# Next batch's queries a step ahead, memory turns woven with the weighted sum, squares, sums and setup in another order, 143 expert tiles and written-out gathers in a cross-attention and mixture-of-experts kernel

## The chip, the cores and the metric

The kernel runs on one core of a Trainium2 chip. The metric is the device time of one execution in microseconds (us). A core has the engines TensorE (PE in the rows; PEld is its weight load), VectorE (DVE), ScalarE (ACT), GpSimd (POOL) and SyncE (SP), each with its own instruction stream; they wait for one another by semaphores.

## The reference

Sixteen batches of 512 rows of width 256 attend to 1601 context rows; of each row's scores only the 32 largest count. Then each row goes to 2 of 16 experts and a shared expert.

```python
q = query @ Wq.T + bq
k = mem_state @ Wk.T + bk
v = mem_state @ Wv.T + bv
scores = jnp.einsum('btd,bsd->bts', q, k) * scale
vals, idx = jax.lax.top_k(scores, top_k)
scores = masked.at[b_ix, t_ix, idx].set(vals)
attn = jax.nn.softmax(scores, axis=-1)
...
x = x + _L0_xattn_ref(_layernorm(x, axis=-1), ctx_1024, 32, ...)
x = x + _L0_ffn_ref(_layernorm(x, axis=-1), ...)
```

The second part computes `silu(xf @ wg) * (xf @ wu) @ wd` for the two chosen experts, weighted by their softmax probabilities, and adds the same form for the shared weights.

## The kernel before

**Attention stage.** The 8192 rows are 64 tiles of 128 rows, four to a batch. One `step(t, b, j, par)` exists for each engine; `walk` runs it over t, with j = 0 to 3 the tile within the batch (the text calls it step 0 to step 3) and pairs of batches as a loop's body on every engine but TensorE, whose stream is written out. In step t:

- TensorE makes the scores of tile t (L1340, 16 matmuls into scoreP, from qT and memT), turns the probabilities of tile t-2 (L1439), projects tile t-3 into outP, and weighs the memory with tile t-2's probabilities (`weigh`, L1445: two halves of 13 chunks).
- ScalarE copies the scores to SBUF (L884, L887), copies turned probabilities (L915), and takes two exponentials of tile t-1 (`exp_score` L932, `exp_rest` L923 and L926).
- VectorE finds the 32 largest of tile t: four rounds of MAX8 (L1163, L1183) and MATCH_REPLACE8 (L1177, L1188, L1142); it also adds tile t-3's projection to the residual (L1093).
- GpSimd subtracts the exponentials of what was not chosen (`mask`, L634, in two pieces) and scatters rows to the experts' lists in DRAM (L626).

Once per batch there is preparation for the next: sums and squares for the layer norm (ScalarE, `sums1` L831, `squares1` L842), its reciprocal root (GpSimd, `rstd_of_squares`, L574 to L580), `normed1` (L813), turning xn (L1397), the queries (`query`, L1340 with xnT and Aqk; copied by `copy_qT`, L802), turning the memory (`turn_mem`, L1390, eight turns through the two banks of turnP; copied by `copy_memT`, L792), and a constant per row (GpSimd, L591 to L606). A turn waits until the bank of two turns ago has been copied. Before, sums stand in step 3, squares in step 0, normed1 at the end of step 1, the turns of xn in step 2, and queries and memory turns in step 3, since qT has one buffer and is read by the scores up to step 3. At the end of step 3 ScalarE copies attT (L977) and makes `normed2` (L821). At its start, the kernel makes Aqk, bias columns, wide biases (L1069 to L1071) and w_row before the first scores.

**Expert stage.** The routed rows are cut into MT tiles of 128 (each expert's list padded to whole tiles); every tile is turned (L1595), multiplied by its expert's weights and stored to `expert_out`. `ewalk` runs the first BODY = 24 tiles written out, then a loop.

**Shared stage.** For each batch TensorE makes the shared expert's products, VectorE adds them (`add_shared`, L1295), GpSimd gathers each row's two expert rows from DRAM (L769) and VectorE adds them with their gates (`add_up`, L1310); SP stores the result.

```python
with pool.Fori(0, NT // (2 * TPB)) as p:
    for h in range(2):
        pool.wait_ge(s_gidx, p * 2 + h + 1)
```

Of the kernel before, what the change touches and what calls it, by code (L numbers as in the profile page):

```python
# [5 lines left out]
P = 128  # L6
# [12 lines left out]
TPB = 4  # L19
# [30 lines left out]
def xattn_moe_kernel(nc, x, ctx_1024, Wq, bq, Wk, bk, Wv, bv, Wo, bo, Wr, Wg, Wu, Wd, Sg, Su, Sd, out):  # L50
# [15 lines left out]
    MT = 2 * NT + E  # L66
    RING = 8
    BODY = 3 * RING
    assert MT % BODY == 0
# [24 lines left out]
    MEM_BEHIND = (0, 1), (2, 3, 4, 5, 6, 7)  # L94
# [8 lines left out]
    with ExitStack() as ctx:  # L103
# [99 lines left out]
        SETUP_COPIES, SETUP_FIRST = 7, 5  # L203
# [46 lines left out]
        staged = xn[:].rearrange("p (q c) f -> p q (c f)", q=2).rearrange("p q (c f) -> p q c f", c=DC)  # L250
        flat_probT = probT[:].rearrange("p c n -> p (c n)")
# [19 lines left out]
        s_setup_c = sem("setup_copied")  # L271
        s_scored = sem("scores_in_psum")
# [99 lines left out]
        def ewalk(eng, step):  # L372

            for i in range(BODY):
                step(i, i)
            with eng.Fori(1, MT // BODY) as p:
                for r in range(BODY):
                    step(p * BODY + r, r)
            for i in range(MT, MT + 6):
                step(i, i % BODY)  # L380
# [23 lines left out]
        def _(sp):  # L404
# [102 lines left out]
            with sp.Fori(1, MT // RING) as p:  # L507
                for r in range(RING):

                    sp.wait_ge(s_eturn, p * RING + (r + 1 - RING))  # L510
                    load_rows(p * RING + r, r)

# [15 lines left out]
            for tile in range(NT - TPB, NT):  # L528
                sp.wait_ge(s_final, 2 * tile + 2)
                sp.dma_start(out_t[:, tile:tile + 1, :], res[:, tile:tile + 1, :]).then_inc(s_out, 16)  # L530
# [4 lines left out]
        def _(pool):  # L535
# [73 lines left out]
            pool.wait_ge(s_setup_c, SETUP_FIRST)  # L609
# [97 lines left out]
            def step(t, b, j, par):  # L707
                if isinstance(t, int) and t >= NT:
                    return drain(t - NT)
                if live(t, 2, NT):  # L710
                    mask(t, j)
                if j == 0 and live(b, 3, B):
# [6 lines left out]
                if j == 1 and live(b, -1, B):  # L719
                    if since(b, 1):  # L720
                        rstd_of_squares(b + 1)
                    else:
                        rstd_of(meanvar, rstd, neg_mean_rstd, s_ln, 4 * TPB, s_lnp, LNK)
# [31 lines left out]
            with pool.Fori(1, MT // RING) as p:  # L755
                for r in range(RING):
                    stage(p * RING + r, r % 2)


            for r in range(RING):  # L760
                pool.wait_ge(s_ystore[r], MT // RING * 16)
            with pool.Fori(0, NT // (2 * TPB)) as p:
                for h in range(2):

                    pool.wait_ge(s_gidx, p * 2 + h + 1)
                    pool.sem_inc(s_held["pool"], 1)
                    for r in range(TPB):
                        for k in range(2):
                            nc.gpsimd.indirect_dma_start(  # L769
                                out=gath[:, h * TPB + r, k, :], out_offset=None, in_=expert_out[:, :],  # L770
                                in_offset=bass.IndirectOffsetOnAxis(ap=gidx[:, h, r, k:k + 1], axis=0)).then_inc(s_gath[h * TPB + r], 16)
# [3 lines left out]
        def _(act):  # L775
# [24 lines left out]
            def copy_qT(c):  # L800
                src = take()
                nc.scalar.activation(qT[:, c, :], src[:], ACT.Identity, scale=SCALE,  # L802
# [50 lines left out]
            nc.scalar.activation(rowc0[:], pvP[:, 16:17], ACT.Copy, scale=SCALE).then_inc(s_setup_c, 1)  # L853
            act.wait_ge(s_setup_p, 4)
            nc.scalar.activation(w_row[:], outP[:, D:2 * D], ACT.Copy).then_inc(s_setup_c, 1)
            nc.scalar.activation(WoT_sb, scoreP[:, 512:1024].rearrange("p (c n) -> p c n", c=DC), ACT.Copy).then_inc(s_setup_c, 1)
# [7 lines left out]
            act.wait_ge(s_setup_c, SETUP_FIRST)  # L864
# [4 lines left out]
            for c in range(DC):  # L869
                copy_qT(c)  # L870
# [3 lines left out]
            def step(t, b, j, par):  # L874
# [19 lines left out]
                def beside(i):  # L894
# [11 lines left out]
                    if j == 2 and i in (1, 2) and live(b, -1, B):  # L906
# [764 lines left out]
```

## Time and profile before

| what | value |
|---|---|
| median of 3 runs | 1533.53 us (1530.01 to 1533.58) |
| profiled execution, its own time | 1532.53 us |
| its span, first to last instruction | 1530.8 us |
| granted TensorE clock, mean | 0.981 |
| attention stage, first VectorE tile to the last tile's start | 32.55 to 1059.06 us |
| expert stage, first to last gate and up products | 1126.83 to 1352.38 us |
| gathers, first to last issue | 1358.03 to 1523.64 us |
| TensorE busy | 1457.7 us |
| VectorE busy | 1231.7 us |

A busy time is the sum of the instructions' intervals on an engine. Matmul intervals overlap by some tenths of a microsecond, so the spacing of starts says more than the busy time. "Idle before" in the timeline is what an engine stood still ahead of an instruction, with what ended it; "issue" means that the profile shows nothing it waited for.

### The profile page before, as it was taken

Reading aid. Unit: us, or ns where it says so; the run is one execution under the profiler, and the core shown is the slowest. Engines: PE = TensorE matmul, PEld = TensorE weight load, DVE = VectorE, ACT = ScalarE, POOL = GpSimd, SP = SyncE. Lnnn points to the kernel's source line nnn. Section 1 sums busy time; section 2 is a strip of 40 time slices with the busy share of each in tenths; the row PEclk is TensorE's granted clock in tenths of the full one; section 3 lists DMA queues with packets and bytes.
Section 4 is the critical chain, followed back from the end, with each engine's and each line's share of the span. In section 5 each row is a group of like instructions: output and inputs, shape, how many; then the busy total and the mean of one; then the engine's idle time right before and its main releaser. Section 6 shows DMA issues by size and latency. Waiting matters only on the chain.

```text
span 1530.8 us, 31253 instructions
## 1 busy us (share of the span) xinstructions
PE 1457.7 (95%) x8853; PEld 1166.5 (76%) x8853; DVE 1231.7 (80%) x1933; ACT 876.1 (57%) x1815; POOL 820.9 (54%) x1193
## 2 busy tenths in 40 slices
PE   7799999999999999999999999998669999999997
PEld 4577878787787877878777787887659999965664
DVE  2999999999999999999999999999443333347777
ACT  3566676767667676666767767664336565531110
POOL 3325355556455565555556455564754444457776
PEclk9999999999999999999999999999779999999999
DMA  6001202112031111302112030111665555536665
GB/s 189 1 1 44 71 11 89 49 51 87 14 99 42 58 57 43 99 16 85 48 52 78 23 99 29 58 42 56 193 202 178 173 169 169 169 124 206 201 199 168
DMA packets 116224, 143.18 MB, mean 94 GB/s; under 512 B 10807, under 2 KB 103790, under 8 KB 116078
## 3 DMA queue, kind: packets, MB, share of 16 engines
q1 hardware_dynamic: 81838, 87.86, 18.6%
q0 software_dynamic: 12352, 33.59, 6.9%
q10 hardware_dynamic: 21888, 19.93, 3.9%
q8 instruction: 74, 1.21, 0.4%
q14 instruction: 72, 0.59, 0.1%
HBM read 86.81 MB, written 54.53 MB: 92 GB/s over the span
## 4 chain that ended last, share of the span: by engine, by line
PE 61%; issue 20%; DVE 14%; ACT 2%; POOL 1%; DMA 1%; SPq 1%; DVEq 1%; POOLq 0%; ACTq 0%
PE scoreP L1340 26%; PE pvP L1445 12%; PE outP L1340 6%; PE turnP L1340 5%; DVE work L1177 4%; PE pvP L1340 4%; PE turnP L1390 3%; DVE work L1188 3%; DVE best L1183 2%; PE turnP L1439 2%; PE turnP L1595 2%; DVE work L1142 2%; PE turnP L1397 1%; ACT memT L792 1%; ACT work L887 1%
## 5 line engine op out<-in xcount | busy, mean ns | idle before, releaser
L1445 PE MATMUL pvP<-probT,mem 128*128 128x128 f32 (+1 forms) x3328 | 427.8, 277 | 0.2
L1445 PEld LDWEIGHTS pvP<-probT,mem 128*128 128x128 f32 (+1 forms) x3328 | 404.7, 193 | 5.4 <-issue 2.0
L1183 DVE MAX8 best<-work 128x8 f32<-128x1601 f32 x192 | 350.1, 1823 | 14.2 <-DVE work L1177 5.3
L1340 PE MATMUL scoreP<-memT,qT 128*128 128x512 f32 (+1 forms) x1024 | 356.0, 500 | 0.8 <-ACT work L887 0.8
L634 POOL TENSOR_TENSOR work<-work 128x1024 f32<-128x1024 f32 (+1 forms) x128 | 220.2, 1741 | 225.9 <-ACT work L926 224.3
L1340 PEld LDWEIGHTS scoreP<-memT,qT 128*128 128x128 f32 x1024 | 188.9, 189 | 145.4 <-issue 123.2
L1188 DVE MATCH_REPLACE8 work<-best,work 128x1601 f32<-128x1601 f32 x128 | 231.8, 1811 | 0.8 <-issue 0.8
L915 ACT ACTIVATE probT<-turnP 128x512 f32<-128x512 f32 (+1 forms) x256 | 124.7, 514 | 101.5 <-PE turnP L1439 101.5
L1340 PEld LDWEIGHTS scoreP<-qT,xn 128*128 128x128 f32 x1152 | 152.4, 194 | 9.5 <-ACT qT L1010 1.8
L1340 PE MATMUL scoreP<-qT,xn 128*128 128x128 f32 x1152 | 153.9, 277 | 0.4
L1268 DVE SCALAR_TENSOR_TENSOR xnT<-xnT,scoreP 128x128 f32<-128x128 f32 x144 | 41.5, 288 | 138.3 <-ACT xnT L1006 138.3
L769 POOL DMA_INDIRECT work<-expert_out,gidx x128 | 126.0, 985 | 47.9 <-issue 46.8
L626 POOL DMA_INDIRECT expert_in<-xn,slot_i x128 | 126.1, 985 | 47.4 <-issue 32.4
L1163 DVE MAX8 best<-work 128x8 f32<-128x1601 f32 x64 | 116.0, 1812 | 37.0 <-ACT work L887 36.6
L1439 PE MATMUL turnP<-ident,work 128*128 128x128 f32 (+1 forms) x832 | 124.8, 277 | 11.6 <-issue 7.6
L884 ACT ACTIVATE work<-scoreP,rowc 128x1024 f32<-128x1024 f32 x64 | 71.3, 1114 | 99.2 <-PE scoreP L1340 92.9
L748 POOL COPY xn<-work 128x256 f32 x144 | 59.8, 415 | 121.0 <-issue 82.9
L1439 PEld LDWEIGHTS turnP<-ident,work 128*128 128x128 f32 (+1 forms) x832 | 100.7, 143 | 22.1 <-issue 8.1
L1142 DVE MATCH_REPLACE8 work<-best,work 128x1601 f32<-128x1601 f32 x64 | 115.9, 1811 | 0.0
L1177 DVE MATCH_REPLACE8 work<-best,work 128x1601 f32<-128x1601 f32 x64 | 115.9, 1811 | 0.0
L1340 PE MATMUL scoreP<-memT,Sgu_sb 128*128 128x512 f32 x256 | 112.5, 592 | 0.0
L926 ACT ACTIVATE work<-work,negmax 128x1601 f32<-128x1601 f32 x64 | 103.6, 1619 | 10.8 <-DVE work L1142 10.8
(175 smaller groups left out, 2165.7 us busy)
## 6 DMA issues: line engine op xcount, KB each, us to landing
mem<-in_ctx_dram SPq DMA_DIRECT2D x16, 1536.0 KB
mem<-expert_in SPq DMA_DIRECT2D x144, 128.0 KB, 2.1
expert_out<-work ACTq DMA_DIRECT2D x144, 128.0 KB, 1.8
res<-in_x_dram SPq DMA_DIRECT2D x16, 512.0 KB, 4.3
kept<-xn2T SPq DMA_DIRECT2D x16, 512.0 KB, 3.0
memT<-kept SPq DMA_DIRECT2D x16, 512.0 KB, 3.7
out_dram<-res SPq DMA_DIRECT2D x15, 512.0 KB, 3.3
expert_in<-xn,slot_i POOLq DMA_INDIRECT x128, 2.4
```

The source lines that it names most:

```text
L626: nc.gpsimd.indirect_dma_start(out=expert_in[:, :], out_offset=bass.IndirectOffsetOnAxis(ap=slot_i[:, q, n, k:k + 1], axis=0), in_=xn2[:, ...
L634: nc.gpsimd.tensor_tensor(prob[:, a:z], prob[:, a:z], rest[:, j % 2, a:z], ALU.subtract).then_inc(s_masked, 1)
L769: nc.gpsimd.indirect_dma_start(out=gath[:, h * TPB + r, k, :], out_offset=None, in_=expert_out[:, :], in_offset=bass.IndirectOffsetOnAxis( ...
L915: nc.scalar.activation(probT[0:r, g[0]:g[-1] + 1, :], src[0:r, 0:len(g) * P].rearrange("p (c n) -> p c n", n=P), ACT.Copy).then_inc(s_turn ...
L1142: nc.vector.match_replace(rest[:, q, :], best[:, q, 8 * ROUNDS - 8:8 * ROUNDS], rest[:, q, :], GONE).then_inc(s_last, 1)
L1163: nc.vector.max(best[:, q, 0:8], score[:, q, :]).then_inc(s_topk, 1)
L1177: nc.vector.match_replace(rest[:, q, :], best[:, q, 0:8], score[:, q, :], GONE).then_inc(s_topk, 1)
L1183: nc.vector.max(b8, rest[:, q, :]).then_inc(s_topk, 1)
L1188: nc.vector.match_replace(rest[:, q, :], b8, rest[:, q, :], GONE).then_inc(s_topk, 1)
L1340: mm = pe.matmul(to, lhsT, rhs, start=(n == 0), stop=(n == len(terms) - 1))
L1439: mm = pe.transpose(to[0:rows(c), n * P:(n + 1) * P], prob[:, c * P:c * P + rows(c)], ident[:])
L1445: mm = pe.matmul(pvP[:, h * P:(h + 1) * P], mem[0:rows(c), mq, c, h * P:(h + 1) * P], probT[0:rows(c), c, :], start=(c == 0), stop=(c == S ...
```

## The change

- qT gets a second buffer, `hid` (used later by the shared stage): `qTs = [qT, hid]`, by batch parity. The queries for the next batch are made in step 2, one before and one after half of the second half's weighing; xn is turned in step 1, normed1 is at the end of step 0, rstd at the start of GpSimd's step 0.
- sums stand in step 2; of the squares two tiles stand in step 3 and two in step 0.
- In step 3 the eight memory turns are woven with the weighing by the counts WOVEN; ScalarE copies all eight before `exp_rest`.
- In the setup the bias columns' products no longer wait for the wide biases; rowc0's product goes to outP; WoT is copied by VectorE; the count that row constants wait for is 4.
- MT is 2 NT + E - 1 = 143; the loops over tiles end with written-out tiles (ScalarE and VectorE from 120 on, SP and GpSimd from 136 on).
- The gathers are written out for 16 batches; in the last batch `add_up` of three tiles stands before `add_shared`, and SP waits for s_shared too.

```diff
-    MT = 2 * NT + E
+    MT = 2 * NT + E - 1
-    MEM_BEHIND = (0, 1), (2, 3, 4, 5, 6, 7)
+    WOVEN = (2, 2, 2, 2, 1, 2, 1, 0)
-        SETUP_COPIES, SETUP_FIRST = 7, 5
+        SETUP_COPIES, SETUP_ROWS = 6, 4
+        qTs = [qT, hid]
...
# GpSimd
+                if j == 0 and live(b, -1, B):
+                    if since(b, 1):
+                        rstd_of_squares(b + 1)
...
-                if j == 1 and live(b, -1, B):
-                    if since(b, 1):
-                        rstd_of_squares(b + 1)
...
-            with pool.Fori(0, NT // (2 * TPB)) as p:
-                for h in range(2):
+            for b in range(B):
+                h = b % 2
+                pool.wait_ge(s_gidx, b + 1)
...
# ScalarE
-                    if j == 2 and i in (1, 2) and live(b, -1, B):
+                    if j == 1 and i in (1, 2) and live(b, -1, B):
                         copy_xnT(i - 1)
...
+                if j == 2 and live(b, -2, B):
+                    sums1(b + 2, (0, 1))
                 if j == 3 and live(b, -2, B):
-                    sums1(b + 2, (0, 1))
-                if j == 0 and live(b, -1, B) and since(b, 1):
-                    squares1(b + 1, (0, 1))
+                    squares1(b + 2, (0, 1))
+                if j == 0 and since(b, 1) and live(b, -1, B):
+                    squares1(b + 1, (2, 3))
...
+                if j == 2 and live(b, -1, B):
+                    copy_qT(0, (par + 1) % 2)
                 if j != 3 and not last_exp:
                     exp_rest()
+                if j == 2 and live(b, -1, B):
+                    copy_qT(1, (par + 1) % 2)
...
                 if j == 3:
-                    for i in range(DC):
-                        if live(b, -1, B):
-                            copy_qT(i)
-                            for m in MEM_BEHIND[i]:
-                                copy_memT((par + 1) % 2, m)
-                        if i == 0:
-                            exp_rest()
+                    if live(b, -1, B):
+                        for m in range(MEM_TURNS):
+                            copy_memT((par + 1) % 2, m)
+                    exp_rest()
...
-                if j == 1 and live(b, -1, B):
+                if j == 0 and live(b, -1, B):
                     normed1(b + 1)
...
# VectorE
+            dve.wait_ge(s_setup_p, 2)
+            nc.vector.tensor_copy(WoT_sb, scoreP[:, 512:1024].rearrange("p (c n) -> p c n", c=DC)).then_inc(s_wot, 1)
...
+                if isinstance(b, int) and b == B:
+                    add_up(B - 1, (q + 1) % 2, range(TPB - 1))
+                    dve.wait_ge(s_final, 2 * NT - 2)
+                    add_shared(B - 1)
+                    dve.wait_ge(s_shared, B * DC)
+                    add_up(B - 1, (q + 1) % 2, (TPB - 1,))
+                    return
...
# TensorE
-            pe.wait_ge(s_wide, 3 * DC)
             for c in range(DC):
-                product(pvP[:, c:c + 1], ...)
-            product(pvP[:, 16:17], ...).then_inc(s_setup_p, 1)
+                mm = product(pvP[:, c:c + 1], ...)
+            mm.then_inc(s_setup_p, 1)
+            pe.wait_ge(s_wide, 2 * DC)
+            product(outP[:, 16:17], ...)
...
                 done = 0
+                if j == 2 and live(b, -1, B):
+                    query(0)
+                    if live(t, 2, NT):
+                        weigh(1, range(SC // 2), mq)
+                        done = SC // 2
+                    query(1)
                 if j == 3 and live(b, -1, B):
-                    for i in range(DC):
-                        query(i)
-                        for m in MEM_BEHIND[i]:
-                            turn_mem(b + 1, (par + 1) % 2, m)
-                            if done < SC - 2:
-                                weigh(1, range(done, done + 2), mq)
-                                done += 2
+                    for m in range(MEM_TURNS):
+                        turn_mem(b + 1, (par + 1) % 2, m)
+                        if WOVEN[m]:
+                            weigh(1, range(done, done + WOVEN[m]), mq)
+                            done += WOVEN[m]
```

On TensorE, the end of step 3 before: from the last of the first half's weighing (pvP) to the next batch's scores. The two queries (xnT, Aqk) stand among the memory turns (ident, mem).

```order
L1445 MATMUL pvP<-probT,mem 128x128 x5
L1340 MATMUL turnP<-xnT,Aqk 128x512 x2
L1390 MATMUL turnP<-ident,mem 128x128 x4
L1445 MATMUL pvP<-probT,mem 128x128 x2
...
L1340 MATMUL turnP<-xnT,Aqk 128x512 x2
...
L1390 MATMUL turnP<-ident,mem 128x65 x2
L1445 MATMUL pvP<-probT,mem 128x128
L1340 MATMUL scoreP<-memT,qT 128x512 x4
```

The same engine in the changed kernel, the end of step 2 and, after the scores, the end of step 3.

```order
L1469 MATMUL pvP<-probT,mem 128x128 x5
L1360 MATMUL turnP<-xnT,Aqk 128x512 x2
L1469 MATMUL pvP<-probT,mem 128x128 x6
L1360 MATMUL turnP<-xnT,Aqk 128x512 x2
L1469 MATMUL pvP<-probT,mem 128x128 x7
...
L1413 MATMUL turnP<-ident,mem 128x65
L1469 MATMUL pvP<-probT,mem 128x128
L1413 MATMUL turnP<-ident,mem 128x65
L1469 MATMUL pvP<-probT,mem 128x128
L1360 MATMUL scoreP<-memT,qT 128x512 x4
```

The queries have moved to step 2, and a chunk stands between the two short turns of 65 rows.

On ScalarE, the end of step 3 before, from `exp_score` (L932) on:

```order
L932 ACTIVATE work<-work,negmax 128x1601
L802 ACTIVATE qT<-turnP,a_bias 128x512
L792 ACTIVATE memT<-turnP 128x512 x2
L923 ACTIVATE best_exp,best_sum<-best,negmax 128x32
L926 ACTIVATE work<-work,negmax 128x1601
L802 ACTIVATE qT<-turnP,a_bias 128x512
L792 ACTIVATE memT<-turnP 128x512 x4
L792 ACTIVATE memT<-turnP 128x65 x2
L977 ACTIVATE attT<-pvP 128x256
```

and in the changed kernel:

```order
L941 ACTIVATE work<-work,negmax 128x1601
L802 ACTIVATE memT<-turnP 128x512 x6
L802 ACTIVATE memT<-turnP 128x65 x2
L932 ACTIVATE best_exp,best_sum<-best,negmax 128x32
L935 ACTIVATE work<-work,negmax 128x1601
L989 ACTIVATE attT<-pvP 128x256
```

`exp_rest` (L932 and L935 now) follows all memory copies, and the query copies are gone from this step.

## Rows read from the trace of the kernel before

**Rows 1.** Window of one batch: length, PE, PEld, DVE, ACT, POOL busy, PEclk, DMA share, GB/s.

```profile
742.00:807.70 65.70, 65.00 (x412) 52.26 (x411) 62.80 (x85) 45.32 (x87) 36.12 (x48) 1.00 0.18 58
```

**Rows 2.** VectorE's timeline: start, duration, instruction, idle before with its releaser.

```profile
158.34 1.83 DVE L1163 MAX8 best<-work 128x8 f32<-128x1601 f32 x1 [1.32 <-ACT work L887]
...
748.78 1.83 DVE L1163 MAX8 best<-work 128x8 f32<-128x1601 f32 x1 [1.50 <-ACT work L887]
...
780.75 1.81 DVE L1163 MAX8 best<-work 128x8 f32<-128x1601 f32 x1
...
790.93 1.83 DVE L1183 MAX8 best<-work 128x8 f32<-128x1601 f32 x1 [0.44 <-DVE work L1188]
...
814.76 1.83 DVE L1163 MAX8 best<-work 128x8 f32<-128x1601 f32 x1 [1.83 <-ACT work L887]
...
1010.67 1.83 DVE L1163 MAX8 best<-work 128x8 f32<-128x1601 f32 x1 [1.15 <-ACT work L887]
```

**Rows 3.** Table of waits: us in total, times, longest.

```profile
DVE best L1163 <- ACT work L887: 36.6, 16, 15.3
```

**Rows 4.** TensorE's timeline over one batch and the next one's start.

```profile
741.92 5.55 PE L1340 MATMUL scoreP<-memT,qT 128*128 128x512 f32 x16
...
758.11 5.55 PE L1340 MATMUL scoreP<-memT,qT 128*128 128x512 f32 x16
...
771.58 5.55 PE L1340 MATMUL scoreP<-memT,qT 128*128 128x512 f32 x16
...
786.32 5.60 PE L1340 MATMUL scoreP<-memT,qT 128*128 128x512 f32 x16
...
793.29 1.10 PE L1340 MATMUL outP<-Cvo,attT 128*128 128x256 f32 x4 [0.49 <-DVE res L1093]
...
797.67 1.88 PE L1340 MATMUL turnP<-xnT,Aqk 128*128 128x512 f32 x4
799.39 0.60 PE L1390 MATMUL turnP<-ident,mem 128*128 128x128 f32 x4
799.83 0.61 PE L1445 MATMUL pvP<-probT,mem 128*128 128x128 f32 x4
...
807.18 0.28 PE L1390 MATMUL turnP<-ident,mem 65*128 65x65 f32 x1 [0.18 <-ACT memT L792]
...
807.57 5.55 PE L1340 MATMUL scoreP<-memT,qT 128*128 128x512 f32 x16
812.96 1.04 PE L1439 MATMUL turnP<-ident,work 128*128 128x128 f32 x8
```

**Rows 5.** ScalarE's timeline: step 1's start, and from step 3's exponentials on.

```profile
761.90 1.11 ACT L884 ACTIVATE work<-scoreP,rowc 128x1024 f32<-128x1024 f32 x1 [1.69 <-PE scoreP L1340]
...
801.52 0.31 ACT L923 ACTIVATE best_exp<-best,negmax 128x32 f32<-128x32 f32 x1
...
807.50 0.23 ACT L792 ACTIVATE memT<-turnP 128x65 f32<-128x65 f32 x1 [0.23 <-PE turnP L1390]
...
812.47 1.12 ACT L884 ACTIVATE work<-scoreP,rowc 128x1024 f32<-128x1024 f32 x1 [1.13 <-issue]
```

**Rows 6.** GpSimd: the mask's first piece (count, busy us, mean ns), and its timeline.

```profile
L634 POOL TENSOR_TENSOR work<-work 128x1024 f32<-128x1024 f32 x64 | 139.3, 2176 | 225.9 <-ACT work L926 224.3 <-issue 0.8
...
759.04 3.16 POOL L634 TENSOR_TENSOR work<-work 128x1024 f32<-128x1024 f32 x2 [5.59 <-ACT work L926]
```

**Rows 7.** TensorE's timeline in the setup, products with the biases.

```profile
12.46 1.47 PE L1340 MATMUL pvP<-bcols,work 128*128 128x1 f32 x12 [1.14 <-DVE work L1071]
```

**Rows 8.** Window in the expert stage, columns as in rows 1 (matmul instructions in brackets).

```profile
1160.00:1200.00 40.00, 39.94 (x307) 37.90 (x306) 14.86 (x52) 24.16 (x77) 18.84 (x52) 1.00 0.61 179
```

**Rows 9.** Gathers: their group (idle before, releasers), then GpSimd's and VectorE's timelines.

```profile
L769 POOL DMA_INDIRECT work<-expert_out,gidx x128 | 126.0, 985 | 47.9 <-issue 46.8 <-DVE gidx L1299 1.1
...
1505.80 0.95 POOL L769 DMA_INDIRECT work<-expert_out,gidx  x1 [1.86 <-issue]
...
1527.66 1.01 DVE L1310 SCALAR_TENSOR_TENSOR res<-work,gates,res 128x256 f32<-128x256 f32 x2 [1.81 <-DMA work<-expert_out,gidx]
```

More of the change, by code:

```diff
@@ L378, in ewalk @@
                     step(p * BODY + r, r)
-            for i in range(MT, MT + 6):
+            for i in range(MT // BODY * BODY, MT + 6):
                 step(i, i % BODY)
@@ L511, in _ @@
                     load_rows(p * RING + r, r)
+            for i in range(MT // RING * RING, MT):
+                sp.wait_ge(s_eturn, i + 1 - RING)
+                load_rows(i, i % RING)
             def finish(b, q):
@@ L529, in _ @@
                 sp.wait_ge(s_final, 2 * tile + 2)
+                sp.wait_ge(s_shared, B * DC - DC + tile % TPB // 2 + 1)
                 sp.dma_start(out_t[:, tile:tile + 1, :], res[:, tile:tile + 1, :]).then_inc(s_out, 16)
@@ L757, in _ @@
                     stage(p * RING + r, r % 2)
+            for i in range(MT // RING * RING, MT):
+                stage(i, i % 2)
             for r in range(RING):
-                pool.wait_ge(s_ystore[r], MT // RING * 16)
-            with pool.Fori(0, NT // (2 * TPB)) as p:
-                for h in range(2):
[L765 to L771, printed above, removed]
+                pool.wait_ge(s_ystore[r], len(range(r, MT, RING)) * 16)
+            for b in range(B):
+                h = b % 2
+                pool.wait_ge(s_gidx, b + 1)
+                pool.sem_inc(s_held["pool"], 1)
+                for r in range(TPB):
+                    for k in range(2):
+                        nc.gpsimd.indirect_dma_start(
+                            out=gath[:, h * TPB + r, k, :], out_offset=None, in_=expert_out[:, :],
+                            in_offset=bass.IndirectOffsetOnAxis(ap=gidx[:, h, r, k:k + 1], axis=0)).then_inc(s_gath[h * TPB + r], 16)
         @block.scalar
@@ L1067, in _ @@
             dve.wait_ge(s_bcol, 2)
-            for c in range(DC):
-                nc.vector.tensor_scalar(bq_wide[:, c, :], ones[:], bcols[:, 0, c:c + 1], None, ALU.mult).then_inc(s_wide, 1)
-                nc.vector.tensor_scalar(bk_wide[:, c, :], ones[:], bcols[:, 1, c:c + 1], None, ALU.mult).then_inc(s_wide, 1)
-                nc.vector.tensor_scalar(bv_wide[:, c, :], ones[:], bcols[:, 2, c:c + 1], None, ALU.mult).then_inc(s_wide, 1)
+            for n, wide in ((0, bq_wide), (1, bk_wide), (2, bv_wide)):
+                for c in range(DC):
+                    nc.vector.tensor_scalar(wide[:, c, :], ones[:], bcols[:, n, c:c + 1], None, ALU.mult).then_inc(s_wide, 1)
+            dve.wait_ge(s_setup_p, 2)
+            nc.vector.tensor_copy(WoT_sb, scoreP[:, 512:1024].rearrange("p (c n) -> p c n", c=DC)).then_inc(s_wot, 1)
             for half in range(2):
@@ L1299, in indices, with add_up @@
                 nc.vector.tensor_copy(gidx[:, h, :, :], yrow_i[:, bass.ds(b * TPB, TPB), :]).then_inc(s_gidx, 1)
-            def add_up(b, h):
-                dve.wait_ge(s_shared, b * DC + DC)
-                for r in range(TPB):
+            def add_up(b, h, tiles=range(TPB)):
+                if not (isinstance(b, int) and b == B - 1):
+                    dve.wait_ge(s_shared, b * DC + DC)
+                for r in tiles:
                     tile = b * TPB + r
@@ L1483, in beside @@
                             mm.then_inc(s_turn, 1)
[L1484 removed]
+                    if j == 1 and i in (1, 2) and live(b, -1, B):
                         if i == 1:
```

35 lines of the change are left out of this document (17 added, 18 removed).

## The prediction

> **What bounds the kernel now.** I read the page's busy times first (table above): TensorE is busy for 1457.7 us of 1530.8 and VectorE nearly all of the attention stage, so the question is where each waits for the other. A window of one batch shows both near full, 65.0 and 62.8 us of 65.7 [rows 1]. Then come the timelines, since the stage repeats itself.
>
> VectorE's batch starts are the clock of the attention stage: from 158.34 to 1010.67 us are 13 batches, 65.56 us each [rows 2]. The batch that starts at 748.78 is followed by one at 814.76 after 1.83 us of waiting for the scores, so VectorE itself needs 64.15. The reader is to see the 0.44 us before 790.93 too: other such gaps are 0.15, or none, and this one stands in every second batch, so its mean need is 64.0 us. The table of waits sums it: 36.6 us in 16 waits, the first of 15.3 in the setup [rows 3]; 21.3 us stand at batch boundaries.
>
> TensorE's scores of steps 0 to 3 start at 741.92, 758.11, 771.58 and 786.32, the next batch's at 807.57 [rows 4]. So its steps take 16.19, 13.47, 14.74 and 21.25 us, where VectorE's are all near 16. In the short steps TensorE runs ahead until it must wait for VectorE's residual (0.49 us before 793.29); in the long one VectorE runs dry. **The steps are uneven, and the waits come from that.** Step 3 must hold step 1's 13.47 (the same tile work), two queries of 1.72 (797.67 to 799.39) and 26 memory turns at 0.44 per four (799.39 to 799.83), 2.86: 19.77 us. It takes 21.25. TensorE needs 64.17 us for a batch and loses 1.48: 0.49 and its latency at the residual, 0.18 before the last turn (807.18), the rest between turns and ScalarE's copies.
>
> **Queries a step ahead.** Two queries go from step 3 to step 2 and eight transposes of xn (0.87) from step 2 to step 1. The steps become 16.19, 14.34, 17.31 and 16.33. Against 16 us per tile TensorE then drifts over 1.7 us, where it was 5.2. How much drift fits? A tile starts on VectorE 6.9 us after its scores start (741.92 to 748.78). The residual wait bound where TensorE started step 3 only 5.6 us after VectorE's step 2 (786.32, 780.75); with the wait, 6.2 is the least. 16 less both leaves 2.9 us. So 5.2 didn't fit and 1.7 does: the residual wait goes, and VectorE waits only for what TensorE's sum exceeds its own. Late next is TensorE itself.
>
> **Memory turns woven.** The new counts put a chunk between the two short turns, where there was none. A turn with its chunks takes 0.89 us, more than ScalarE's copy, so copies hide; I leave 0.15 us a batch.
>
> **What ScalarE pays.** The last exponential of step 3 stood between copies; it now follows all eight. The last copy ends 0.16 us after TensorE's next scores start (807.50 plus 0.23, against 807.57), the two exponentials take 0.31 and 1.62 [rows 5], so they end at +2.1. GpSimd's first mask piece takes 2.18 [rows 6]: +4.4, and TensorE turns it at +5.4 (812.96). That is a cover of 1.0 us; without it TensorE waits at once. Then follow attT and normed2, to about +4.4, where the same stood at +3.8. In every second batch ScalarE then stands 1.13 us on issue (before 812.47), at the end of its loop's body. There the score copies end near +7.1 and the first probT copy near +7.8, where TensorE wants it at +7.1: 0.7 us lost, 0.35 a batch.
>
> Sums, squares and normed1 trade places at equal work. At the end of step 0 ScalarE gets 0.97 us more, out of the 1.69 it idles before 761.90 [rows 5]. GpSimd's four operations for rstd (about 1.9 us with their gaps) move ahead of the scatters of step 0. Those ended at 753.45 (759.04 less 5.59 idle, rows 6) and would end near 758.3, as rstd waits for squares that end near 750.3; the mask starts at 759.04. Cover 0.7 us, and 2.3 more until TensorE asks. I cost it at nothing.
>
> So a batch takes 64.17 + 0.15 + 0.35 = 64.67 us. Thirteen give 13 x (65.56 - 64.67) = **11.6 us**. The first boundary's wait (1.3, rows 2) goes, as batch 1 starts with little to weigh, and the spare drift, 2.9 less 1.7, is a lead of 1.2 that the first batches use up before VectorE waits. Together **14.1**. The bounds: all 21.3 go (VectorE alone), or only 7 (half).
>
> **Setup.** TensorE idles 1.14 us before the column products until the sixth wide bias [rows 7]. Now these start once bcols is copied, some 1.3 us earlier, and four wide biases are enough for the rest, ready by then. **1.3 us** off the first scores; bounds 0 and 2. The copy of WoT goes to VectorE, which then waits for x.
>
> **Expert tiles.** 307 matmul instructions in 40 us at 12 a tile make 1.56 us [rows 8]. One tile of 144 goes: **1.5 us**. Steps 120 to 142 do the same work written out as in the loop.
>
> **Gathers.** The end is GpSimd's chain of 128 indirect DMAs (table above), then VectorE's last two adds at 1527.66 [rows 9]. Writing it out leaves the 0.99 and 0.30 us of each. It could remove the gap of 1.86 before 1505.80, at the start of the loop's last turn, so the bounds are 0 and 1.56. I take **0**: the group's 47.9 us of idle time are some 125 gaps of 0.30, 7.1 before the first, 0.8 for indices and this one, so that the loop's other turns cost nothing. The Trainium skill, "Runtime: NRT & Kernel Launch", section "Instruction fetch mechanics", says that a taken branch to a page outside the window stalls on its fetch; by it the written-out form is the cheaper, and the sum 1.56 lower. The trace agrees at ScalarE's loop end, not at most turns of this loop.
> The last batch's first adds now stand beside the last gathers, ahead of add_shared. The wait of 1.81 before 1527.66 shows that only the last gather counts; nothing is costed. The skill's "SBUF — State Buffer", section on who interferes with whom, states that a VectorE instruction with two SBUF inputs and a GpSimd one that reads SBUF exclude each other; this speaks against the edit, and by it the last gathers, and the sum, could come some tenths later. SP's added wait for s_shared is met before the last add.
>
> **Sum.** 14.1 + 1.3 + 1.5 = 16.9 off the profiled execution's 1532.5: 1515.6. That execution is 1.0 below the median of the runs, so some **1516** for a median.
>
> **Rivals.**
> - *VectorE becomes the bound*: all boundary waits go, and the gather's gap: 1533.5 - 21.3 - 1.3 - 1.5 - 1.6 = 1508. For it: VectorE's 64.0 is close to TensorE's 64.17. Against: TensorE's small gaps. 0.10.
> - *TensorE is full already.* Busy shows 65.0 of 65.7 us [rows 1], so only 0.7 a batch is to be had: 15 x 0.7 + 2.8 gives 1520. For it: the row. Against: matmul intervals overlap, and starts show 1.48 lost. 0.14.
> - *GpSimd's step 0 overflows*: scatters behind rstd push the mask 0.5 us past its 3.0 of cover: 15 x 0.5 on 1516, 1523.5. 0.07.
> - *Slower: the exponentials behind eight copies.* Place: TensorE's first turn of probabilities in step 0. If they end over 1.0 us later than placed, TensorE waits in each of 15 batches; from 2.2 us on, 15 x 1.2 eats the gain. At 2.6 it is 1516 + 15 x 1.6 = 1540. For it: the thin cover. Against: the copies' pace is TensorE's own. 0.05.
> - *It doesn't do what it says*: step 2 with 17.3 us is the long one now, and the boundary wait moves there. Half of the 14.1 goes: 1523. 0.04.
>
> My forecast has 0.60, with a range of its own of 1511 to 1520. The range of 1508 to 1524 reaches to the terms' bounds and the milder rivals. 0.3% is 4.6 us, about what a measurement of this kernel can tell from no change. Faster by more 0.93, within it 0.03, slower by more 0.04.
>
> **What would show it.** VectorE's batch spacing near 64.7 and its waits for scores under 8 us beyond the first; TensorE's steps near 16.2, 14.3, 17.3 and 16.5; no residual wait in step 3; the first VectorE tile near 31.2; the expert stage 1.5 shorter; gathers still 165.6 us. A spacing over 65.3, or TensorE waiting for the mask in step 0, would make it wrong.

## The result, and the profile after

The changed kernel takes **1509.62 us** (median of 4 runs, 1509.16 to 1510.58), the one before beside it 1532.51 (4 runs, 1530.01 to 1533.58): a ratio of 0.9854, with an interval of 0.9837 to 0.9871. The profiled execution took 1510.58 us with a span of 1508.9, 21.9 us less than the span before.

VectorE's timeline, the starts of the first tile and of four batches (to be read beside [rows 2]):

```profile
30.20 1.83 DVE L1174 MAX8 best<-work 128x8 f32<-128x1601 f32 x1 [13.12 <-ACT work L896]
...
153.97 1.80 DVE L1174 MAX8 best<-work 128x8 f32<-128x1601 f32 x1
...
604.71 1.82 DVE L1174 MAX8 best<-work 128x8 f32<-128x1601 f32 x1
...
670.21 1.83 DVE L1174 MAX8 best<-work 128x8 f32<-128x1601 f32 x1 [1.72 <-issue]
...
990.91 1.82 DVE L1174 MAX8 best<-work 128x8 f32<-128x1601 f32 x1
```

Thirteen batches from 153.97 to 990.91 take 64.38 us each, where they took 65.56. Nearly all waits for scores are gone. In their place stand four idle times put down to issue, such as the 1.72 before 670.21, each where VectorE's loop over two batches branches back (run h below takes the branches away). The table of waits, us in total, times, longest, has both kinds [rows 3]:

```profile
DVE best L1174 <- ACT work L896: 13.7, 3, 13.1
DVE best L1174 <- issue: 7.2, 4, 1.9
```

TensorE's timeline from one step 3 to the next [rows 4] gives steps of 16.50, 16.19, 14.34 and 17.30 us, 64.33 for the batch, without a wait before the last turn of memory. From the third batch on these lengths recur to 0.1 us in 11 of 13 batches; in two, step 2 is 0.5 and 0.7 longer.

```profile
709.44 5.60 PE L1360 MATMUL scoreP<-memT,qT 128*128 128x512 f32 x16
...
725.55 0.28 PE L1413 MATMUL turnP<-ident,mem 65*128 65x65 f32 x1
...
725.94 5.55 PE L1360 MATMUL scoreP<-memT,hid 128*128 128x512 f32 x16
731.32 1.03 PE L1463 MATMUL turnP<-ident,work 128*128 128x128 f32 x8
...
742.13 5.55 PE L1360 MATMUL scoreP<-memT,hid 128*128 128x512 f32 x16
...
756.47 5.55 PE L1360 MATMUL scoreP<-memT,hid 128*128 128x512 f32 x16
...
773.77 0.65 PE L1360 MATMUL scoreP<-memT,hid 128*128 128x512 f32 x1
```

ScalarE's timeline from the last copy of memory on, then GpSimd's in the same step 0:

```profile
725.86 0.23 ACT L802 ACTIVATE memT<-turnP 128x65 f32<-128x65 f32 x1 [0.23 <-PE turnP L1413]
725.98 0.31 ACT L932 ACTIVATE best_exp<-best,negmax 128x32 f32<-128x32 f32 x1
...
726.29 1.62 ACT L935 ACTIVATE work<-work,negmax 128x1601 f32<-128x1601 f32 x1
...
730.03 1.10 ACT L893 ACTIVATE work<-scoreP,rowc 128x1024 f32<-128x1024 f32 x1
```

```profile
728.21 3.73 POOL L642 TENSOR_TENSOR work<-work 128x1024 f32<-128x1024 f32 x2
734.29 0.20 POOL L582 TENSOR_TENSOR rstd<-squares,eps_sum 128x4 f32<-128x4 f32 x1 [2.35 <-ACT passed_by L852]
...
743.06 3.15 POOL L642 TENSOR_TENSOR work<-work 128x1024 f32<-128x1024 f32 x2 [0.84 <-ACT work L935]
```

The exponentials end 2.0 us after TensorE's scores start, the first mask piece (which starts at +2.27 here and takes 2.18 us, [rows 6]) near +4.45, and TensorE turns it at +5.38: 0.9 us later, without a wait. The next mask piece starts 0.84 us after the last scatter, so GpSimd's longer queue stays under its cover. ScalarE shows none of the issue gap that stood at its loop's end [rows 5], here or at any other batch of the stage.

Where the 21.9 us come from: the first VectorE tile starts 2.35 us sooner (32.55 to 30.20), the last batch 19.76 sooner (1010.67 to 990.91), so 17.4 lie between; the first gather is 21.01 sooner (1358.03 to 1337.02), another 1.25 in the expert part; the gathers' chain takes 165.75 us where it took 165.61; and from the last gather's issue to the end are 6.1 us where there were 7.2.

### The profile page after: what moved, and what is told of

The parts are those of the page before. It is cut to its first block, busy times and chain, and to the rows that moved or that the text cites. A ratio compares the mean times of both kernels' runs of the same rounds, so it can differ in the third digit from the quotient of the medians.

```text
span 1508.9 us, 31033 instructions
## 1 busy us (share of the span) xinstructions
PE 1447.2 (96%) x8841; PEld 1165.4 (77%) x8841; DVE 1230.4 (82%) x1932; ACT 875.6 (58%) x1811; POOL 821.0 (54%) x1191
## 4 chain that ended last, share of the span: by engine, by line
PE 77%; issue 11%; DVE 8%; POOL 1%; DMA 1%; SPq 1%; ACT 1%; DVEq 0%; POOLq 0%; ACTq 0%
PE scoreP L1360 33%; PE pvP L1469 19%; PE outP L1360 7%; PE turnP L1360 5%; PE turnP L1463 4%; PE pvP L1360 4%; PE turnP L1413 2%; DVE work L1188 2%; PE turnP L1623 2%; DVE best L1194 2%; DVE work L1199 2%; PE turnP L1420 1%; DVE work L1153 1%; POOL work L779 1%; POOL expert_in L634 1%
## 5 line engine op out<-in xcount | busy, mean ns | idle before, releaser
L1469 PE MATMUL pvP<-probT,mem 128*128 128x128 f32 (+1 forms) x3328 | 434.4, 277 | 0.0
L1469 PEld LDWEIGHTS pvP<-probT,mem 128*128 128x128 f32 (+1 forms) x3328 | 411.5, 193 | 18.5 <-issue 14.7
L1360 PE MATMUL scoreP<-memT,qT 128*128 128x289 f32 (+1 forms) x512 | 178.1, 500 | 0.5 <-ACT work L896 0.5
L1360 PE MATMUL scoreP<-memT,hid 128*128 128x289 f32 (+1 forms) x512 | 177.9, 499 | 0.0
L1360 PEld LDWEIGHTS scoreP<-memT,qT 128*128 128x128 f32 x512 | 94.2, 189 | 73.1 <-issue 61.9
L1360 PEld LDWEIGHTS scoreP<-memT,hid 128*128 128x128 f32 x512 | 94.3, 189 | 72.0 <-issue 61.5
L1463 PEld LDWEIGHTS turnP<-ident,work 128*128 128x128 f32 (+1 forms) x832 | 100.7, 143 | 20.3 <-issue 6.2
```

Of the source, the lines that this page charges most:

```text
L1360: mm = pe.matmul(to, lhsT, rhs, start=(n == 0), stop=(n == len(terms) - 1))
L1463: mm = pe.transpose(to[0:rows(c), n * P:(n + 1) * P], prob[:, c * P:c * P + rows(c)], ident[:])
L1469: mm = pe.matmul(pvP[:, h * P:(h + 1) * P], mem[0:rows(c), mq, c, h * P:(h + 1) * P], probT[0:rows(c), c, :], start=(c == 0), stop=(c == S ...
```

## The experiments

All ran beside the kernel before, whose medians in the three sets were 1532.02, 1532.06 and 1532.04 us.

### The pieces of the attention's change

**a. The changed kernel with the old weave and the exponential in its old place.**

```diff
-    WOVEN = (2, 2, 2, 2, 1, 2, 1, 0)
+    WOVEN = (2, 2, 2, 2, 2, 2, 0, 0)
...
-                        for m in range(MEM_TURNS):
+                        for m in range(2):
                             copy_memT((par + 1) % 2, m)
                     exp_rest()
+                    if live(b, -1, B):
+                        for m in range(2, MEM_TURNS):
+                            copy_memT((par + 1) % 2, m)
```

> The changed kernel with two edits taken back: the memory turns woven as before (two chunks behind each of the first six turns, none between the two short ones), and the last exponential of step 3 after the second memory copy instead of after all eight. Theory (the queries a step ahead even out TensorE's steps, and that is the gain): step 3 of TensorE grows from 16.50 to some 16.7 to 16.9 us, the batch from 64.33 to 64.5 to 64.7, the whole by 3 to 5 us, to some 1513. Rival (the weave carries the gain): the batch goes back to over 65.2 us and the time over 1522.

Measured: 1526.6 us, ratio 0.9965 (0.9951 to 0.9979). From the third batch on the steps are 16.19, 14.35, 17.30 and 17.72, 65.56 together, no shorter than before. The forecast of 1513 missed: queries a step ahead alone give next to nothing a batch. Beside c (below), which has the new setup on the old order, they give less than nothing: there a batch takes 65.29 on VectorE, and the time is 1525.87. Its waits:

```profile
DVE best L1177 <- ACT work L896: 34.2, 15, 13.0
...
PE turnP L1416 <- ACT memT L802: 16.9, 31, 2.6
```

So VectorE waits for scores as before, and TensorE for ScalarE's copies, in a step that no longer has queries.

**b. The kernel before with the weave alone**: both queries, then the eight turns with the new counts, the exponential behind all copies.

```diff
                     for i in range(DC):
                         query(i)
-                        for m in MEM_BEHIND[i]:
-                            turn_mem(b + 1, (par + 1) % 2, m)
+                    for m in range(MEM_TURNS):
+                        turn_mem(b + 1, (par + 1) % 2, m)
...
+                    if live(b, -1, B):
+                        for i in range(DC):
+                            copy_qT(i)
+                        for m in range(MEM_TURNS):
+                            copy_memT((par + 1) % 2, m)
+                    exp_rest()
```

> The kernel before with the new weave alone: in step 3 both queries first, then the eight memory turns with the new counts, and the last exponential after all copies. Theory (uneven steps): step 3 stays above 20.5 us, VectorE still waits at the batch boundaries, and the batch moves from 65.6 by 0 to -0.4 us, the whole to 1527 to 1533. The exponential ends later by then, behind two query copies too, so the mask may be late: up to +0.5 us a batch instead. Rival (the weave carries the gain): the batch falls below 64.8 us and the time below 1521.

Measured: 1536.82 us, ratio 1.0034 (1.0021 to 1.0047), so slower by 4.8 us: over the 1527 to 1533 of its theory, and within the half microsecond a batch that it named for a late exponential. Step 3 falls from 21.0 and 21.25 in turn to 20.3 and 20.9 us, step 0 grows from 16.19 to 16.82, and to 18.1 to 18.3 where ScalarE's loop branches back, since ScalarE's issue gap now falls into the queue behind the late exponential. TensorE waits there for the copy of the probabilities:

```profile
PE pvP L1444 <- ACT probT L915: 9.9, 13, 1.8
```

and in ScalarE's timeline, behind such a step 3:

```profile
418.69 1.11 ACT L884 ACTIVATE work<-scoreP,rowc 128x1024 f32<-128x1024 f32 x1 [1.27 <-issue]
```

Queries alone give nothing (a), weave and exponential alone cost (b), and together they give over 1 us a batch. The next two take a's edit apart.

**l. The changed kernel with only the exponential in its old place** (the second part of a's diff).

> The changed kernel with step 3's exponential back between the second and the third copy of turned memory (the table of woven counts stays the new one). With both old, TensorE's batch was 65.56 us, not 64.33, with one wait of 0.78 us and one of 0.18 for a copy in step 3. Theory A (the place of the exponential does it): the 1.9 us of exponentials stand in front of six copies, the fifth turn waits 0.7 to 0.8 us, step 3 lasts 17.6 to 17.8 us, a batch 65.4 to 65.6, and the time is 1524 to 1527 us. Theory B (the counts of the weave do it): step 3 stays at 16.5 to 16.7 us, a batch at 64.3 to 64.6, and the time is 1509 to 1513 us.

Measured: 1523.06 us, ratio 0.9945 (0.9931 to 0.9958). Step 3 takes 17.50 us and a batch 65.33 from the fourth batch on: **1.00 us** for the place, with a wait of 0.78 as theory A has it and a time 1 us under its range. TensorE's timeline in a step 3:

```profile
730.84 0.61 PE L1472 MATMUL pvP<-probT,mem 128*128 128x128 f32 x4
732.23 0.66 PE L1416 MATMUL turnP<-ident,mem 128*128 128x128 f32 x4 [0.78 <-ACT memT L802]
```

The fifth turn waits because ScalarE's two exponentials stand ahead of the third copy:

```profile
729.76 0.31 ACT L932 ACTIVATE best_exp<-best,negmax 128x32 f32<-128x32 f32 x1
...
730.07 1.62 ACT L935 ACTIVATE work<-work,negmax 128x1601 f32<-128x1601 f32 x1
731.59 1.07 ACT L802 ACTIVATE memT<-turnP 128x512 f32<-128x512 f32 x2
```

In the kernel before, TensorE did the second query (1.72 us of [rows 4]) at this very point, and the exponentials hid behind it. By this order of work, that query is the cover, and the change moves it away; no run puts other work in its place.

**m. The changed kernel with only the old counts** (the first part of a's diff).

> The changed kernel with the counts of the weave alone as before (2, 2, 2, 2, 2, 2, 0, 0); the exponential stays behind all eight copies. Theory A (the place of the exponential does it): only the last, small turn of memory waits some 0.2 us for its copy, step 3 lasts 16.5 to 16.7 us, and the time is 1509 to 1513 us. Theory B (the counts do it): step 3 lasts 17.6 to 17.8 us and the time is 1524 to 1527 us. In between, say 1516 to 1520, both carry a part.

Measured: 1513.69 us, ratio 0.9877 (0.9861 to 0.9892), a little over theory A's range. The last turn waits 0.18 us in each batch; step 3 takes 16.72 and a batch 64.56: **0.22 us** for the counts. 1.00 and 0.22 make a's 1.23 to the hundredth. Its span is 4.2 us longer than the changed kernel's. Of this 3.0 are none of the edit's, since its setup is that much longer (below); thirteen times 0.22 would be 2.9 more, but the two steps that are 0.5 and 0.7 longer in the changed kernel are not longer here. Two of its executions took 1514.8 and two 1512.5, and the trace is of one of the former, so the long setup may not be in all four.

```profile
PE turnP L1413 <- ACT memT L802: 3.5, 17, 0.6
```

**i. More work ahead of the exponential.** One and four more ScalarE copies, into scratch.

```diff
                             copy_memT((par + 1) % 2, m)
+                        for m in range(4):
+                            nc.scalar.activation(passed_by[:, m, :], res[:, b * TPB + TPB + m, :], ACT.Copy)
                     exp_rest()
```

> The changed kernel with one more ScalarE copy (128x256, some 0.3 to 0.4 us) ahead of step 3's exponential. Theory A (the exponential, the mask piece behind it and TensorE's turn of the next step 0 have 0.8 us of cover): no TensorE wait in step 0, batches of 64.33 us, 1509 to 1511 us. Theory B (there is no such cover): 0.3 to 0.4 us a batch, 1514 to 1516 us.

> The same with four such copies, 1.2 to 1.6 us of ScalarE. Theory A (0.8 us of cover): what goes past the cover, 0.4 to 0.8 us, comes out as a TensorE wait in each batch's step 0, ahead of the turn of the probabilities or of the first product with them; batches of 64.7 to 65.1 us, 1515 to 1522 us. Theory B (the exponential has several us of cover): 1509 to 1511 us. Theory C (all of it shows, because something else behind the exponential is late too): 1.2 to 1.6 us a batch, over 1526 us.

Measured: 1510.85 us with one (0.9859, 0.9844 to 0.9875), batches of 64.33; 1519.45 with four (0.9921, 0.9907 to 0.9934), batches of 64.98 and 65.24. So one copy (0.31 us) hides, and four, which move the exponentials by 1.24 us, cost some 0.75 a batch: a cover of about half a microsecond in all. TensorE's timeline with four:

```profile
731.37 5.55 PE L1362 MATMUL scoreP<-memT,hid 128*128 128x512 f32 x16
737.08 1.09 PE L1465 MATMUL turnP<-ident,work 128*128 128x128 f32 x8 [0.16 <-POOL work L642]
738.01 1.03 PE L1362 MATMUL outP<-Cvo,attT 128*128 128x256 f32 x4
739.07 1.13 PE L1471 MATMUL pvP<-probT,mem 128*128 128x128 f32 x8
```

The turn starts 5.71 us after the scores instead of 5.38, so the mask's own path has a cover of 0.9; another 0.2 is lost between outP and the next product, which needs ScalarE's late copy, and the rest at later turns.

### Which engine is the bound now

**h. VectorE's walk over the attention tiles written out.**

```diff
-            walk(dve, step)
+            for t in range(NT + 2 * TPB):
+                step(t, t // TPB, t % TPB, t // TPB % 2)
```

> The changed kernel with VectorE's walk over the attention tiles written out, so that it takes no branch back (four branches, each followed by 1.7 to 1.9 us of issue in the changed kernel's trace). Theory A (TensorE is the bound, VectorE has next to no slack left): the four idle times go, VectorE waits for the scores instead, of TensorE's three waits for the residual (2.7 us together) at least two go, each batch takes 64.33 us and the time falls by 1 to 2.7 us, to 1507 to 1508.6 us. Theory B (VectorE is the bound): all 7.2 us of the four idle times come off, 1502 to 1503 us. Theory C (written-out code has its own fetch stalls, or the idle time is not the branch's): no change, 1509 to 1510.5 us, and idle times of the same size at other places.

Measured: 1509.25 us, ratio 0.9852 (0.9839 to 0.9866). Its span is 1507.6, 1.3 less than the changed kernel's; the medians, 0.4 apart, don't tell the two kernels from each other. By its time it could be theory C as well. The trace tells: the four idle times are gone, from the fifth batch on VectorE's batches take 64.33 or 64.34 us, TensorE's two longer steps (1.2 us together) are as short as the others, and of the saved 7.2 us all but 1.7 come back (the last batch starts at 989.17 for 990.91), in waits for scores of 0.3 us and smaller gaps, since VectorE now goes at TensorE's pace. Its rows for the attention stage:

```profile
DVE best L1174 <- ACT work L896: 16.1, 10, 13.3
...
DVE best L1194 <- issue: 0.5, 2, 0.4
```

**f. A lighter TensorE**, the router's logits from one half of the width; the other half of the sum is left out.

```diff
-                                             [(xn2T[:, k, n * P:(n + 1) * P], Wr_sb[:, k, :]) for k in range(DC)])
+                                             [(xn2T[:, k, n * P:(n + 1) * P], Wr_sb[:, k, :]) for k in range(1)])
```

> The changed kernel with the router's logits summed over one half of the width only (the other half of the sum is left out): 8 fewer TensorE instructions in a batch, 0.9 us of its 64.33. Theory A (TensorE and VectorE are both full: VectorE's 63.7 us of work a batch and its four idle times of 1.8 us after branches back add up to all but 0.6 us of its time): VectorE has nothing to give, the time falls by at most 1.5 us, to 1508 to 1509.6 us, and TensorE shows waits of some 0.5 us a batch for the residual. Theory B (TensorE alone is the bound): 16 batches times 0.9 us come off, 1495 to 1497 us.

Measured: 1509.8 us, ratio 0.9855 (0.984 to 0.987). Nothing comes off, though step 0 is 0.89 us shorter (15.30). Batches take 63.70 us, VectorE's own time, and 65.5 to 65.8 where VectorE branches back. TensorE's waits for the residual rise from 4.1 us in the changed kernel:

```profile
PE outP L1360 <- DVE res L1104: 11.6, 9, 1.5
```

**p. Both.**

> The changed kernel with both: the router's logits from one half of the width (the other half of the sum is left out; TensorE 0.9 us less a batch) and VectorE's walk over the attention tiles written out (1.8 us less in four places). Theory A (both engines are full): now a batch takes what VectorE's own work takes, 63.7 us, against 64.33 before; over 14 batches 9 us come off, and the time is 1499 to 1502 us, though each edit alone gave 0 to 1.5 us. Theory B (TensorE alone is the bound): as the light TensorE alone. Theory C (a third wait binds, such as ScalarE's copies in step 3): 1505 to 1509 us, with waits on TensorE for turned memory's copies.

Measured: 1501.97 us, ratio 0.9802 (0.9788 to 0.9815): 7.7 us below the changed kernel, where each edit alone gave 0.4 at most; the last batch starts 7.7 sooner on VectorE (983.22 for 990.91). From the third on most batches take 63.70, the longest 64.07. Two of VectorE's batch starts:

```profile
536.67 1.82 DVE L1174 MAX8 best<-work 128x8 f32<-128x1601 f32 x1
...
600.37 1.82 DVE L1174 MAX8 best<-work 128x8 f32<-128x1601 f32 x1
```

With that, two full engines are shown: TensorE's sum is 64.33 us a batch, VectorE's 63.70 with 0.55 for its branches on the mean.

### Setup

**c. The kernel before with the new setup alone; n. the changed kernel with the old setup.**

```diff
-        SETUP_COPIES, SETUP_FIRST = 7, 5
+        SETUP_COPIES, SETUP_ROWS = 6, 4
...
-            pe.wait_ge(s_wide, 3 * DC)
             for c in range(DC):
-                product(pvP[:, c:c + 1], [(Wk_sb[:, o, c * P:(c + 1) * P], bcols[:, 0, o:o + 1]) for o in range(DC)])
+                mm = product(pvP[:, c:c + 1], [(Wk_sb[:, o, c * P:(c + 1) * P], bcols[:, 0, o:o + 1]) for o in range(DC)])
+            mm.then_inc(s_setup_p, 1)
+            pe.wait_ge(s_wide, 2 * DC)
...
```

> The kernel before with the new setup alone. Theory: the first VectorE tile starts 2.35 us earlier (30.2 instead of 32.55 us), 1.3 us from the wait for wide biases and the rest because TensorE's granted clock doesn't fall to half between 14 and 18 us; everything after moves by the same, so the span is 2.0 to 2.4 us shorter. Rival (the clock's fall comes back somewhere else, or the head start is lost at the first boundary): the first tile 2.35 us earlier, but the span by less than 1 us.

> The changed kernel with the setup as it was (six wide bias products before the first product, the constants in one group, ScalarE's copy of turned Wo before the first turns). The new setup put alone on the kernel before took 6.6 us off its span where the first VectorE tile began only 2.4 us earlier. Theory A (the setup is worth its head start, and the rest there came from fewer small waits of the older order): the first VectorE tile starts at 32.4 to 32.6 us, TensorE runs at half clock for 3 to 4 us of the setup again, batches stay at 64.33 us, and the time is 1511 to 1513 us. Theory B (the setup is worth more than its head start here too): 1515 to 1517 us, with batches over 64.5 us.

Measured: c 1525.87 us (0.9967, 0.9953 to 0.9981); n 1513.9 (0.9879, 0.9864 to 0.9894), against 1509.62. In spans the setup is worth 6.6 us on the old kernel and 4.9 on the new, in medians 6.2 and 4.3. That is more than the 2.4 of c's theory, and n's time lies between its two theories. The first VectorE tile starts 2.8 us sooner in c (29.72, from 32.55) and 3.4 later in n (33.62, from 30.20). The rest comes later and by small amounts. From the third batch to the last, c's batches take 65.29 us for 65.56, and n's 64.50 for 64.38; TensorE's waits for the residual from 60 to 1010 us are 2.8 us in c against 6.4, and 4.7 in n against 2.7. Why a later start makes these waits more isn't shown.

The head start itself is in part a matter of TensorE's pace. The eight turns of xn, in the changed kernel, in m, which has the same setup code, and in n:

```profile
13.56 1.04 PE L1420 MATMUL turnP<-ident,xn 128*128 128x128 f32 x8
```

```profile
15.66 1.91 PE L1420 MATMUL turnP<-ident,xn 128*128 128x128 f32 x8
```

```profile
15.85 1.92 PE L1416 MATMUL turnP<-ident,xn 128*128 128x128 f32 x8
```

In n the granted clock from 14 to 20 us is 0.50, the lower level of 1.2 GHz, and before it TensorE had stood idle for 1.41 us, as for 1.14 in the kernel before [rows 7], whose clock is 0.59 from 14 to 16 us and 0.56 from 16 to 18. Of the eleven kernels with the new setup, ten show the short turns; m shows the long ones, without such a pause and with a clock column of 1.00, and its first VectorE tile is at 33.22. Of the three with the old setup, b alone shows short turns, after a pause of 0.91, and its first tile is at 31.79, 1.6 us behind the changed kernel's. So, with one trace of each kernel, removing the pause saves 1.2 us up to the turns and 1.6 up to the first tile by itself, and mostly, not always, the slow stretch as well. What set off the one in m isn't known.

### The tail

**d. The changed kernel with the last batch's shared part added before all four tiles' gathered rows, as before.**

```diff
-                if isinstance(b, int) and b == B:
-                    add_up(B - 1, (q + 1) % 2, range(TPB - 1))
-                    dve.wait_ge(s_final, 2 * NT - 2)
-                    add_shared(B - 1)
-                    dve.wait_ge(s_shared, B * DC)
-                    add_up(B - 1, (q + 1) % 2, (TPB - 1,))
-                    return
```

> The changed kernel with the last batch's adds in the old order: add_shared before all four tiles. Theory (VectorE's adds with two SBUF inputs hold up GpSimd's last gather): the last gather lands 4.0 us after its issue instead of 3.0, its issue takes about 1.2 us instead of 0.95, and the span is 1.0 us longer. Rival (the 1.0 us at the end came from how the engines happened to stand): the last add still starts some 3.0 us after the last gather's issue and the span is the same within 0.3 us.

Measured: 1511.39 us, ratio 0.9867 (0.985 to 0.9883), span 1509.3, 1.8 us more in the medians and 0.4 in the spans. The last gather and the last adds, first of the changed kernel, then of d:

```profile
1502.77 0.95 POOL L779 DMA_INDIRECT work<-expert_out,gidx  x1 [0.31 <-issue]
...
1505.74 1.00 DVE L1323 SCALAR_TENSOR_TENSOR res<-work,gates,res 128x256 f32<-128x256 f32 x2 [0.30 <-DMA work<-expert_out,gidx]
```

```profile
1502.30 1.20 POOL L779 DMA_INDIRECT work<-expert_out,gidx  x1 [0.30 <-issue]
...
1506.17 1.01 DVE L1322 SCALAR_TENSOR_TENSOR res<-work,gates,res 128x256 f32<-128x256 f32 x2 [1.67 <-DMA work<-expert_out,gidx]
```

In d 3.87 us pass from the last gather's start to the last adds, as before the change (4.02, [rows 9]); in the changed kernel 2.97. The edit is worth 0.9 us in this stretch (the last gather starts 0.47 sooner in d, which hides half of it in the spans): the gather itself is 0.25 shorter and its data land 0.65 sooner. VectorE's adds of gathered rows fill 2.2 us of this stretch in d and 1.0 in the changed kernel. That these adds are the cause is argued from what runs beside what; only their order was varied.

## Why the prediction came out as it did

1516 was forecast, 1508 to 1524 as the range; it is 1509.6. The direction and the range held, the size was 6 us short, and the share that each part has was partly wrong. Of the profiled execution 16.9 us were to go, and 21.9 went; the rest of the 6 is that the profiled execution stood 1.0 under the median before and 1.0 over it after.

- **Steps**: 16.2, 14.3, 17.3 and 16.5 forecast; 16.19, 14.34, 17.30 and 16.50 measured. The way of adding a step up from spacings of starts holds to 0.05 us, the 0.15 left for the weave in step 3 included.
- **Attention, 14.1 forecast, 17.4 measured. The step that failed is ScalarE's loop end**, 0.35 us a batch, 4.6 in thirteen. Its gap of 1.13 [rows 5] isn't in the changed kernel at all. Some of the 4.6 is lost again to VectorE's branches (below), and the first batches gave 2.0 us where 2.5 were forecast. The gap is plain in the kernel before, in c and in b, the three with the old order, and in b it makes step 0 last 18.2 against 16.82. So the mechanism is real, but here it doesn't happen; why the gap goes away isn't settled. It is absent from all nine versions with the queries moved and the exponential behind the copies. In a and l nothing can be told: there ScalarE waits for the scores at the loop's end, and a gap as long would be hidden, as in l:

```profile
800.43 2.06 ACT L831 ACTIVATE xn<-res,neg_mean_rstd,rstd 128x256 f32 x4
803.75 1.11 ACT L893 ACTIVATE work<-scoreP,rowc 128x1024 f32<-128x1024 f32 x1 [1.25 <-PE scoreP L1363]
```

- **Which part earns it.** The text gave the gain to the queries and listed the exponential's move as a price. Run a falls flat: with queries moved but the exponential among the copies, TensorE loses 1.23 us in step 3. The move isn't a price but the condition, most likely because the query was the exponentials' cover (l). The claim that uneven steps alone cause the waits falls with it.
- **What the exponential pays**: end at +2.1, mask at +4.4, turn at +5.4 forecast; +2.0, +4.45, +5.38 measured. On the mask's path the cover is 0.9 by run i, near the 1.0 forecast, but the copies behind the exponential slip too, and in all it is about 0.5. So the rival at 1540 had its price too low: past 1.0 us it charged only the excess, 0.24 a batch for a delay of 1.24, and this cost 0.75 a batch, 9.8 us in all. The delay itself didn't happen.
- **The weave**: 0.15 left; TensorE's 64.33 against the 64.17 forecast as its need. The counts alone are worth 0.22.
- **VectorE's need**: 64.0 forecast, 63.70 measured. What was missed is its own loop end: four gaps of 1.7 to 1.9 us, hidden before under waits for scores of the same length [rows 2]. They turn VectorE from nearly bound to bound, and cost 1.2 to 1.7 us by the traces of h, which the medians don't resolve. The rival with VectorE as the bound put 0.10 on a time 1.6 us from the measured one; f and p show that both engines bind, so neither it nor the forecast had it whole. By the Trainium skill, "Runtime: NRT & Kernel Launch", section "Instruction fetch mechanics", a taken branch to a page outside the window stalls; in h these gaps go with the branches, as that rule has it, while ScalarE takes its branches in the changed kernel without a gap.
- **TensorE is full already** (0.14): refuted, since 65.6 fell to 64.33 with the same instructions.
- **Setup**, 1.3 forecast, 2.35 measured to the first tile: the pause was sized about right (the column products start 1.1 us sooner) and the slow stretch behind it was left out. With its aftermath the setup is worth 4.9 us in the changed kernel (n), so part of what is booked under attention is the setup's.
- **Expert tile**, 1.5 forecast, 1.25 measured to the first gather.
- **Gathers**, 0 forecast: right. The gap of 1.86 stands before the same gather, the 114th of 128, though there is no loop any more, so it isn't the branch's (what it is isn't known), and the rule's 1.56 isn't there to be had:

```profile
1484.74 0.95 POOL L779 DMA_INDIRECT work<-expert_out,gidx  x1 [1.86 <-issue]
```

- **Tail**, nothing forecast, 0.9 gained. "Only the last gather counts" was right; that the adds beside it seem to set how soon it is done (d) was not seen. By the Trainium skill, "SBUF — State Buffer", section "Who interferes with whom", a VectorE instruction with two SBUF inputs, as these adds are, and a GpSimd one that reads SBUF exclude each other. The prediction turned this against the edit. Three gathers beside the moved adds do take 1.10, 1.01 and 1.13 us, but the last one, the only one that counts, has become the short one.

## What to carry to other kernels

Before moving work out of a long step, ask what it covered there: a transfer of 1.7 us of TensorE's work took the cover from two exponentials, and without the second edit the whole gain was gone. When two engines are within 1% of each other, lightening one may show nothing (0 and 0.4 us here) and lightening both 8 us; test them together. An idle time at a loop's end that hides under a wait comes out once the wait is removed, so price it with the wait.

## What the runs showed of the hardware

ScalarE's issue gap of 1.1 to 1.3 us at a loop's end was there in three kernels and gone in nine with its instructions in another order, and VectorE's gaps at its own branches, hidden before, showed as 1.7 to 1.9 us. And the same setup code ran its eight turns in 1.04 us in one kernel and 1.91 in another (m), which moved the first VectorE tile by 3 us: a difference of 3 us or less between two kernels here needs a look at the first VectorE tile before it is put down to the edit.
